# Regrouping the sorted mixture of experts (six octets and two) and moving its weight turns and first loads

## The diff under test

- The two groups of sorted rows hold octets 0 to 5 and octets 6 and 7 (55 + 23 = 78 tiles).
- The twelve groups of weight transposes stand in octets 0 to 6: one of the first eight in slot 3 of each of octets 0 to 6 (a second one in slot 6 of octet 0), and the four of the down weights in slot 6 of octets 3 to 6. The eight use half of bank X, the others bank Q; the router's logits now use Q.
- The table of tiles of the first group is made in octet 7, its row numbers in the first slot of the drain, and the first three quads are loaded from the attention's program, into memory of the second half of the context that is no longer used.
- The eight indirect stores of octet 6 are issued by GpSimd in the expert stage.
- The gathers of the first group's results are issued after the load of the last quad (before: ahead of it); the additions to x start by another tile number.

```diff
-GROUPS = (range(0, OCTETS - 1), range(OCTETS - 1, OCTETS))
+BUFS = 5
+EARLY = 3
+GROUPS = (range(0, OCTETS - 2), range(OCTETS - 2, OCTETS))
...
+    def load_tiles(self, sp, q):
+        for j, n in enumerate(self.quads.members[q]):
+            g, i = self.quads.tiles[n]
+            at = sp.value_load(self.starts[g][0:1, i:i + 1], min_val=0, max_val=self.groups[g].rows // P - 1)
+            sp.dma_start(self.tile_rows[q % BUFS][:, j, :], self.groups[g].xs[bass.ds(at * P, P), :]
+                         ).then_inc(self.in_loaded[q % BUFS], 16)
...
         def when(r):
             b, n = r + 1, r + 2
+            first = [(b, 4), (b, 5), (b, 6), (b, 6), (b, 7), (n, 0), (n, 0)]
...
-            return [(b, 4), (b, 4), (b, 5), (b, 5), (b, 6), (b, 6), (b, 7), (b, 7), (b, 7), (n, 0), (n, 0), (n, 1), (n, 1)]
+            return first + [(n, 1), (n, 1), (n, 2), (n, 2), (n, 3), (n, 4)]
...
-        DUE = {(step, *at): r for r in GROUPS[0] for step, at in zip(STEP, when(r))}
+        DUE = {(step, *at): r for r in range(OCTETS - 1) for step, at in zip(STEP, when(r))}
         SENT = [(at, r, n) for r in GROUPS[0] for n, at in enumerate(sent_when(r))]
+        WEIGHTS = {(0, 3): 0, (0, 6): 1, **{(k - 1, 3): k for k in range(2, 8)}, **{(k - 5, 6): k for k in range(8, 12)}}
+        HI = {(0, 4): 0, (0, 6): 1, **{(k - 1, 4): k for k in range(2, 8)}, **{(k - 5, 7): k for k in range(8, 12)}}
+        LO = {(0, 5): 0, (0, 7): 1, **{(k - 1, 5): k for k in range(2, 8)}}
...
-        def weights_due(o, j):
-            k = OB * (o - OCTETS + 1) + j
-            return k if 0 <= k < 12 else None
+        def weights_bank(k):
+            return X1 if k < 8 else Q
...
             R.load_down(sp, ins)
+            R.wait_rows(sp, 0)
+            for q in range(EARLY):
+                R.load_tiles(sp, q)
...
-                if (o, j) == (OCTETS, 2):
-                    R.vector_ends(dve, 0, X1)
+                if (o, j) == (OCTETS - 1, 5):
+                    R.vector_ends(dve, 0, X0)
+                if (o, j) == (OCTETS - 1, 6):
                     R.vector_table(dve, 0)
-                if (o, j) == (OCTETS, 4):
-                    R.vector_words(dve, 0, X1)
+                if (o, j) == (OCTETS, 0):
+                    R.vector_words(dve, 0, X0)
...
-            for q in range(len(QUADS)):
+            for q in range(EARLY, len(QUADS)):
                 if TILES[QUADS[q][0]] == (1, 0):
-                    sp.wait_ge(R.s["rows_ready"], 2)
-                    sp.wait_ge(R.scattered[LAST % RB], 16 * 2 * OP * (LAST // RB + 1))
-                if q == len(QUADS) - 1:
-                    for last in range(QUAD[NA - 1] + 1 - SPARE, QUAD[NA - 1] + 1):
-                        sp.wait_ge(stored[last % SPARE], 16 * upto(last, SPARE))
-                    for o in GROUPS[0]:
-                        gather(o)
+                    R.wait_rows(sp, 1)
                 load(q)
+            for last in range(QUAD[NA - 1] + 1 - SPARE, QUAD[NA - 1] + 1):
+                sp.wait_ge(stored[last % SPARE], 16 * upto(last, SPARE))
+            for o in GROUPS[0]:
+                gather(o)
...
+            for n in range(OP):
+                R.pool_scatter(pool, LAST - 1, n)
             for n in range(N):
+                if n < OP:
+                    R.pool_scatter(pool, LAST - 1, OP + n)
                 store_tile(n)
...
-                if n >= NA + 9:
-                    add((n - NA - 9) // 2, (n - NA - 9) % 2)
-            for m in range(N + 3 - NA - 9, 2 * OCTETS):
+                if n >= ADDS:
+                    add((n - ADDS) // 2, (n - ADDS) % 2)
+            for m in range(N + 3 - ADDS, 2 * OCTETS):
                 add(m // 2, m % 2)
```

More of the change, by code:

```diff
@@ L169, in __init__ @@
         self.ys = nc.dram_tensor(f"expert_y{g}", (2 * self.tokens + (2 * RE - 1) * P, D), F32).ap()
+class Quads:
+    def __init__(self, groups):
+        self.tiles = [(g, i) for g in range(2) for i in range(groups[g].tiles)]
+        self.members = [[n for n in range(len(self.tiles)) if self.tiles[n][0] == g and self.tiles[n][1] // OP == q]
+                        for g in range(2) for q in range((groups[g].tiles + OP - 1) // OP)]
+        self.of = {n: q for q, tiles in enumerate(self.members) for n in tiles}
 class Routing:
@@ L185, in __init__ @@
         self.place = far("octal_place", [P, 8])
-        names = ("masks index pad_ready padded home consts w_raw w_turned w_hi w_lo wd_ready aggr newton x_hat turn turned logits copied second "
+        names = ("masks index pad_ready padded home consts w_raw w_turned wd_turned w_hi w_lo wd_ready aggr newton x_hat turn turned logits copied second "
                  "top ratio sums rank dest to_ready count table lined packed rows_ready")
@@ L189, in __init__ @@
         self.scattered = [sem(f"r_scattered{i}") for i in range(RB)]
+        self.in_loaded = [sem(f"r_tiles_loaded{i}") for i in range(BUFS)]
+        self.quads = Quads(self.groups)
     def constants_pool(self, pool):
@@ L289, in load_down, with rows_at, wait_rows @@
                      ins["L1_ffn_w_down"].rearrange("e o f -> o e f")).then_inc(self.s["w_raw"], 16)
+    def rows_at(self, at):
+        size = OP * ROW * 4
+        half = PAIRS // 2 * D * 4
+        self.tile_rows = [self.c.nc.alloc_sbuf_tensor_at(
+            f"tile_rows{i}", [P, OP, ROW], F32, offset=at + (half + i * size if i < EARLY else (i - EARLY) * size))
+            for i in range(BUFS)]
+    def wait_rows(self, sp, g):
+        sp.wait_ge(self.s["rows_ready"], g + 1)
+        for b in range(RB):
+            sp.wait_ge(self.scattered[b], 16 * 2 * OP * len([o for o in range(GROUPS[g][-1] + 1) if o % RB == b]))
+    def load_tiles(self, sp, q):
[4 more added lines that the diff above has]
+                         ).then_inc(self.in_loaded[q % BUFS], 16)
     def group_at(self, k, tile):
@@ L301, in tensor_weights @@
         if k == 0:
+            pe.wait_ge(s["w_raw"], 32)
+        if k == 8:
             pe.wait_ge(s["w_raw"], 48)
-        need(pe, s["w_lo"], min(k, 8))
-        need(pe, s["wd_ready"], k - 8)
+        if k < 8:
+            need(pe, s["w_lo"], k)
+        else:
+            need(pe, s["wd_ready"], k - 8)
         for p in range(OP):
             last = pe.transpose(bank[:, p * P:(p + 1) * P], self.raw[k // 4][:, k % 4 * OP + p, :], self.c.ident[:])
-        last.then_inc(s["w_turned"], 1)
+        last.then_inc(s["w_turned" if k < 8 else "wd_turned"], 1)
     def scalar_weights(self, act, k, bank):
-        act.wait_ge(self.s["w_turned"], k + 1)
-        src = bank[:].rearrange("p (e f) -> p e f", e=2)
+        src = bank[:, 0:4 * P].rearrange("p (e f) -> p e f", e=2)
         if k < 8:
+            act.wait_ge(self.s["w_turned"], k + 1)
             act.copy(self.group_at(k, self.gate_up[0]), src).then_inc(self.s["w_hi"], 1)
         else:
+            act.wait_ge(self.s["wd_turned"], k - 7)
             act.copy(self.group_at(k, self.down), src).then_inc(self.s["wd_ready"], 1)
@@ L318, in vector_weights @@
         dve.wait_ge(self.s["w_hi"], k + 1)
-        dve.tensor_tensor(self.group_at(k, self.gate_up[1]), bank[:].rearrange("p (e f) -> p e f", e=2),
+        dve.tensor_tensor(self.group_at(k, self.gate_up[1]), bank[:, 0:4 * P].rearrange("p (e f) -> p e f", e=2),
                           self.group_at(k, self.gate_up[0]).bitcast(F32), ALU.subtract).then_inc(self.s["w_lo"], 1)
@@ L1500, in stage_attention1 @@
         R.raw.append(nc.alloc_sbuf_tensor_at("w_down_raw1", [P, RE * 2, P], F32, offset=ctx_at))
+        R.rows_at(ctx_at)
         work = sb("inv_work2", [P, 1, PAIRS])
@@ L1553, in when @@
             b, n = r + 1, r + 2
+            first = [(b, 4), (b, 5), (b, 6), (b, 6), (b, 7), (n, 0), (n, 0)]
             if r < OCTETS - 3:
-                return [(b, 4), (b, 5), (b, 6), (b, 6), (b, 7), (b, 7), (n, 0), (n, 1), (n, 2), (n, 3), (n, 3), (n, 4), (n, 6)]
+                return first + [(n, 1), (n, 2), (n, 3), (n, 3), (n, 4), (n, 6)]
             if r == OCTETS - 3:
-                return [(b, 4), (b, 5), (b, 6), (b, 6), (b, 7), (b, 7), (n, 0), (n, 1), (n, 2), (n, 2), (n, 3), (n, 3), (n, 4)]
-            return [(b, 4), (b, 4), (b, 5), (b, 5), (b, 6), (b, 6), (b, 7), (b, 7), (b, 7), (n, 0), (n, 0), (n, 1), (n, 1)]
+                return first + [(n, 1), (n, 2), (n, 2), (n, 3), (n, 3), (n, 4)]
+            return first + [(n, 1), (n, 1), (n, 2), (n, 2), (n, 3), (n, 4)]
         def sent_when(r):
@@ L1566, in sent_when @@
                 return [(n, 7), (n + 1, 0), (n + 1, 0), (n + 1, 1), (n + 1, 2), (n + 1, 2), (n + 1, 3), (n + 1, 3)]
-            if r == OCTETS - 3:
-                return [(n, j) for j in (4, 4, 5, 5, 6, 6, 7, 7)]
-            return [(n, j) for j in (2, 2, 2, 3, 3, 3, 4, 4)]
-        DUE = {(step, *at): r for r in GROUPS[0] for step, at in zip(STEP, when(r))}
+            return [(n, j) for j in (4, 4, 5, 5, 6, 6, 7, 7)]
+        DUE = {(step, *at): r for r in range(OCTETS - 1) for step, at in zip(STEP, when(r))}
```

(94 more changed lines are left out.)

## What the kernel has to compute

```python
x = x + jnp.tanh(g_xattn[0]) * _L0_xattn_ref(ctx_1024, _layernorm(x), ...)
x = x + jnp.tanh(g_ffn[0]) * _L0_ffn_ref(_layernorm(x), ...)
x = x + jnp.tanh(g_xattn[1]) * _L1_xattn_ref(ctx_1024, _layernorm(x), ...)
x = x + jnp.tanh(g_ffn[1]) * _L1_ffn_ref(_layernorm(x), ...)

def _L1_ffn_ref(x, router_w, w_gate, w_up, w_down):     # x: 64 x 64 tokens of 128 values
    routing = softmax(xf @ router_w.T)
    top_w, top_i = lax.top_k(routing, 2)
    top_w = top_w / sum(top_w)
    combine[token, top_i] += top_w
    h = silu(xf @ w_gate[e].T) * (xf @ w_up[e].T)       # e: 8 experts, 256 hidden values
    return sum over e of (h @ w_down[e].T) * combine[:, e]
```

## Baseline

| | before |
|---|---|
| median of 3 runs | 1649.45 us (1645.15 to 1649.71) |
| profiled execution | 1647.76 us, span 1646.0 us, granted clock 0.958 |
| PE busy | 1418.8 us (86%) |
| PE weight loads busy | 1178.8 us (72%) |
| VectorE (DVE) busy | 1111.1 us (68%) |
| ScalarE (ACT) busy | 956.7 us (58%) |
| GpSimd (POOL) busy | 538.1 us (33%) |

### One profiled run, no edit

How to read it: one execution, slowest core, us unless ns; L and a number is a source line. 1 busy time by engine, 2 the same in 40 slices (tenths; PEclk the granted TensorE clock), 3 DMA queues, 4 the chain that set the end, 5 groups by cost and what they waited for, 6 DMA issues and landing times. The chain is left out here.

```text
span 1646.0 us, 33209 instructions
## 1 busy us (share of the span) xinstructions
PE 1418.8 (86%) x11869; PEld 1178.8 (72%) x11869; DVE 1111.1 (68%) x2585; ACT 956.7 (58%) x1525; POOL 538.1 (33%) x517
## 2 busy tenths in 40 slices
PE   2777479989999999999999999958999988638993
PEld 2666468868888888888888888846777776527872
DVE  7888376676666766767667666545789898536554
ACT  2887266657666666666776766516665555225551
POOL 2334232132322331322223223112235444323762
PEclk9999599999999999999999999989999999779997
DMA  8100000099960000000000000050000000002325
GB/s 244 34 1 1 17 1 1 2 156 187 35 65 2 1 1 1 2 1 2 1 2 1 2 2 1 1 156 0 19 11 16 14 16 16 17 26 68 96 87 163
DMA packets 124850, 60.43 MB, mean 37 GB/s; under 512 B 41817, under 2 KB 120113, under 8 KB 124562
## 3 DMA queue, kind: packets, MB, share of 16 engines
q1 hardware_dynamic: 120146, 48.92, 16.5%
q0 software_dynamic: 4544, 9.38, 1.7%
HBM read 28.84 MB, written 29.44 MB: 35 GB/s over the span
## 5 line engine op out<-in xcount | busy, mean ns | idle before, releaser
L1285 ACT ACTIVATE gelu<-psG,b_cols 128x512 f32<-128x512 f32 x256 | 176.3, 689 | 173.4 <-PE psG L139 152.9
L1385 PE MATMUL psDown<-w_down,hidden 128*64 128x128 f32 x4096 | 252.0, 276 | 0.6 <-DVE expert_out L1170 0.6
L1164 DVE SCALAR_TENSOR_TENSOR hidden<-psU,b_cols,gelu 128x512 f32<-128x512 f32 x256 | 188.8, 746 | 76.9 <-ACT gelu L1285 49.9
L1385 PEld LDWEIGHTS psDown<-w_down,hidden 128*64 128x64 f32 x4096 | 220.9, 137 | 18.4 <-DVE expert_out L1170 8.9
L1170 DVE TENSOR_TENSOR expert_out<-psDown,b_down 128x512 f32<-128x512 f32 x128 | 87.9, 687 | 147.9 <-PE psDown L1385 147.8
L1117 POOL TENSOR_TENSOR combine_sum<-combine_sum,combineT 128x512 f32<-128x512 f32 x48 | 61.4, 1279 | 346.6 <-ACT combineT L1299 346.6
L1146 POOL TENSOR_TENSOR dispatchT<-dispatchT,dispatch_inv 128x512 f32<-128x512 f32 x64 | 67.8, 1059 | 232.0 <-DVE dispatch_inv L1265 232.0
L1631 POOL TENSOR_TENSOR probs<-probs,row_sum 128x512 f32<-128x512 f32 x64 | 66.3, 1037 | 198.5 <-DVE row_sum L1734 198.2
L137 PE MATMUL psU<-slots_hi,w_up_hi 128*128 128x512 f32 x256 | 102.6, 401 | 10.7 <-DVE hidden L1164 10.7
L137 PE MATMUL psG<-slots_hi,w_gate_hi 128*128 128x512 f32 x256 | 103.2, 403 | 1.8 <-ACT max_c_row L1340 0.7
L2028 POOL DMA_INDIRECT expert_y<-tile_y,tile_to x78 | 75.3, 965 | 80.5 <-DVE tile_y L2063 40.1
(11 more groups left out here) (378 smaller groups left out, 3521.1 us busy)
## 6 DMA issues: line engine op xcount, KB each, us to landing
sorted_x<-empty_rows SPq DMA_DIRECT2D x1, 14784.0 KB, 87.5
tile_rows<-sorted_x SPq DMA_DIRECT2D x78, 65.0 KB
ctx<-in_ctx SPq DMA_DIRECT2D x8, 512.0 KB, 7.2
expert_ys<-expert_y SPq DMA_DIRECT2D x16, 256.0 KB, 5.2
sorted_x<-empty_rows SPq DMA_DIRECT2D x1, 2496.0 KB, 17.3
x<-in_x SPq DMA_DIRECT2D x4, 512.0 KB, 6.3
w_gate_raw<-in_L_ffn_Wg SPq DMA_DIRECT2D x1, 2048.0 KB, 11.4
w_up_raw<-in_L_ffn_Wu SPq DMA_DIRECT2D x1, 2048.0 KB, 17.0
```

The costliest lines, as they stand in the source:

```text
L1164: dve.scalar_tensor_tensor(hid[e][:, half, :], U[half][:], bcol[:, 1, 4 * ch + 2 * e + half:][:, 0:1], gel[half][:], ALU.add, ALU.mult).th ...
L1285: act.activation(gel[half][:], G[half][:], ACT.Gelu, bias=bcol[:, 0, 4 * ch + 2 * e + half:][:, 0:1]).then_inc(s["gelu"], 1)
L1385: last = pe.matmul(DN[e * SEQ:(e + 1) * SEQ, j, :], hid[e][:, half, b * SEQ:(b + 1) * SEQ], wd[:, 2 * ch + e, half, :], start=(half == 0 a ...
```

## Forecast, written ahead of the run

TensorE's waits in two stretches, octet 7 with the drain and the last quad, were taken to bound the kernel's end. Savings 38 + 19 + 5 - 6 = 56 us, a little more if TensorE keeps its clock: 1590 us, range 1571 to 1611.

## On the chip

Faster: a run takes 3.1% less time than it did.

| | before | after |
|---|---|---|
| median (lowest to highest, 8 runs each) | 1649.34 us (1645.15 to 1650.99) | 1596.15 us (1594.45 to 1599.78) |
| ratio, 95% interval | | 0.9687 [0.9673, 0.9700] |
| span of the profiled execution | 1646.0 us | 1598.5 us |
| granted clock | 0.958 | 0.963 |

The kernel is 53 us (3.1%) faster.

A forecast was written before the change was run, and what follows sets the result against it.

The forecast's parts named there:

- the wait near the end: Before the last quad's transposes: loading that quad ahead of the gathers saves most of a gap of 19 us.
- The main cause: Octet 7 to the first expert tile: no weights there saves some 25 us, stores out of the drain about 20 more.
- The turns in octets 0 to 6: Octets 0 to 6: the twelve moved weight turns go nearly wholly onto the path, costing about 8 us with some waits.
- The first loads: After the attention: octet 6's stores out of the drain and tiles loaded early, first expert tile about 20 us sooner.
- The wait for the last quad: Near the end: the last quad loaded before the gathers saves most of the gap of 19 us.
- The end: Final stretch: additions beside the tiles gain about 5 us; a second gather with its additions adds about 6 us.
- GpSimd's eight more stores: Expert stage: with eight more stores GpSimd runs close to its limit; no size given.
- The rival with its 1655 us: Octets: new turns stall seven octets by some 8 us each, eating the gain: about 1655 us; slower given 0.02.

## Looking back

### Why the prediction came out right, and where its steps did not

The forecast was 1590 us, from 1571 to 1611; measured were 1596.15 us. Direction and range hold, and so does the main mechanism; the step that was mis-sized is the wait near the end. That the sum came this near is in part luck: about 8 us that the forecast booked too much at the last quad (the last load of tiles) was offset by 7.9 us won in octets 0 to 6, which it did not foresee.

**The main cause.** TensorE waited in octet 7, in the drain behind it and up to the first expert product, and two edits shortened that stretch; each is worth about 15 us of the changed kernel's time. With only the twelve weight turns put back into octet 7 and the drain the kernel took 1612.02 us instead of 1596.15 us: each turn again waited for VectorE's subtraction of the one before, 23.1 us in all. With only the grouping of seven octets and one put back it took 1611.28 us: the eight stores of octet 6 again lay between the last routing and the first load, and TensorE stood 23.65 us instead of 7.08 us; part of this is probably owed to the twelve early loads, which in that kernel come behind the stores and still ahead of the change of stages; no run separates it. From ScalarE's copy of octet 7's head to the first product the two kernels took 23.2 and 18.5 us more than the changed one (forecast: 25 and 20). Together with the shorter octets the two edits moved the first expert product from 1483.27 to 1442.80 us; 40.5 us were measured where 38 us had been forecast (its terms, 25 and 20 less 8, give 37).

**The turns in octets 0 to 6.** Forecast: they cost about 8 us there, since VectorE is busy 18.68 of 20 us. Its terms do not add up to that: eight subtractions of 0.68 us and twelve turns of 0.7 us are 5.4 and 8.4 us, 13.8 us if all of it goes onto the path. Measured up to octet 7's head copy in slot 2 of octet 6, which takes in ten of the twelve turns: with the turns put back at the end, octets 0 to 6 took 240.1 us, with the change 245.7 us, so the cost is 5.6 us for these ten, good to about 1 us. What the forecast left out is that the change also rearranged the routing and won 7.9 us there (248.0 us before), so the octets came out 2.3 us shorter. In the kernel before, TensorE waited 5.8 us in these octets for ScalarE's copy ahead of the router's logits; with the logits a slot later that wait is gone, which is most of the 7.9 us. When they were moved one slot earlier again, 2.8 us came back in the trace, because there the wait hid part of another one; why it did not in the kernel before is open.

**The first loads.** Forecast: with octet 6's stores out of the way and the tiles loaded ahead, the first tile follows the attention by a few us, about 20 us gained. Loading twelve tiles (three quads of four) ahead gained nothing: without early loads the kernel took 1596.95 us, with three quads 1596.15 us. SyncE needs 1.11 us for each load, twelve of them last from 1425.4 to 1438 us, and the stages change only after the last; with one quad the first transposes came 4.5 us sooner and the kernel took 1593.98 us, which the intervals don't separate from 1596.15 us. So the gain that the forecast put here came from the grouping, with which the stores leave the drain. The Trainium skill, in "Perfetto Trace Analysis", section What "DMA-bound" means, says that where a sequencer's track is solid DMA slices, that time is descriptor generation and not data movement; this trace is not that case: of the 1.11 us between two loads the transfer's own instruction took 0.34 us, and reading its address from memory another 0.27 us, while the transfer engines were busy 25% of the time from 1425.4 to 1438.2 us. Which part of the issue sets the pace no run here shows. The Trainium skill, in "DMA: Bandwidth & Descriptors", section Rules for kernel authors, advises to issue a DMA early and wait for it late; here the traces bear that out for the first quad only (first transposes 75.3 us after the last head copy with one quad, 80.6 us with none, 79.8 us with three), since a barrier stood behind the issues of the others.

**The wait for the last quad (the step that failed).** Forecast: taking the gathers out from ahead of the load of the last quad (the last tiles, here three) saves most of a gap of 19 us. That gap was read from the chain of waits, between a store at 1598.06 and the transposes at 1617.02 us. The chain follows what released the last load; TensorE meanwhile still worked on earlier tiles until 1607.65 us and stood only 9.4 us, as its own timeline in the kernel before shows:

```profile
1607.27 0.38 PE L2180 MATMUL psHT<-ident,hidden 128*128 128x128 f32 x2
1617.02 0.90 PE L2164 MATMUL psXT<-ident,tile_rows 128*128 128x128 f32 x3 [9.36 <-DMA tile_rows<-sorted_x]
```

From the first product to the last result the gain was 10.9 us: the 9.4 us, and about 1.5 us by which the work behind these transposes ran faster (13.7 us to the last result before, with a granted clock of 0.62 in the first 5 us; 12.1 us after). And the order of the gathers was not needed for it: with the gathers ahead of the last load again the kernel took 1598.62 us without that wait, because a first group of six octets is complete early enough. In the kernel with seven octets and one again, where the gathers stay last, the wait is absent too: either edit alone, the order or the grouping, removes it.

**The end.** Forecast: 5 us gained by adding beside the tiles, 6 us lost by a second gather behind the first. Measured: the first gather follows the last result by 4.1 us instead of 5.8 us, so 1.8 us were gained; the last store has to land ahead of the gather in either kernel. The second round, from 1583.43 to 1588.93 us and with a slightly longer second gather, cost 5.7 us. The end grew by 3.9 us.

In sum 40.5 + 10.9 + 1.8 - 5.7 = 47.5 us of span (53.2 us between the medians), forecast 56 us. GpSimd's eight more stores in the last stage cost TensorE no wait that the trace shows. The rival with its 1655 us, stalls in every octet, did not occur: octets 0 to 6 became 2.3 us shorter.

### What to carry to other kernels

- A gap in the chain of waits is the time of the release path. Before it is booked as a gain, read in the timeline of the engine that sets the time how long that engine stood: 9.4 us here, not 19.
- Work that an engine chain does one item per slot, each item waiting for the one before, belongs beside a stage that keeps the engines busy: here ten of the twelve items cost 5.6 us there, and all twelve 23 us in the last octet and the drain.
- Ahead of a barrier of all engines, issue only the transfers whose data the next stage needs first; each issue keeps the barrier shut, here 1.11 us a load. In the trace this was worth 4.5 us; the kernel's times do not separate it from nothing.

### What was not expected of the hardware

- The loads of 65 KB with an address read from a register were issued 1.11 us apart by SyncE. With four loads in place of twelve the first transposes came 4.5 us sooner, while the transfer engines were busy 25% of the time: the issue, not the transfer, set when the stage could change.
- At the start of the experts the first product took 0.79 us after the change as before it (0.48 us later on, at a granted clock of 1.00), although TensorE had waited 7.08 us instead of 16.99 us. The granted clock of the window from 1440 to 1460 us was 0.82, so the shorter wait did not keep the full clock of 2.4 GHz.
